# Longer runs of products and reductions, with two units copied away by ScalarE

## What was changed

From the second stage on, batches have eight units (before: four), and the batch behind is summed after the seventh unit of the next. The second and fourth unit of each run are copied from PSUM to `prod` by ScalarE, and VectorE multiplies these in place after the other units of the run. `prod` has 15 places (before 12), `raw` has places for eight groups (before four). From the seventh group of the second stage on, two groups are transposed in one event. GpSimd waits, inside each group, for the landing of the group before; and where a place of `raw` is reused after a double event it waits for a unit of products.

```diff
-PROD_RING = 12
-LAG = 3
-RAW_RING = 4
+PROD_RING = 15
+RAW_RING = 8
-STAGES = (1, 1, 1, 1)
+STAGES = ((1,) * GROUPS, (1,) * 6 + (2,) * 5, (2,) * 8, (2,) * 8)
-BATCH_UNITS = (4, 4, 4, 4)
+BATCH_UNITS = (8, 8)
+FIRST_BATCH_UNITS = (4, 4, 4, 4)
+SPILL_AT = (1, 3)
+PACE = 8
...
 def summed_behind(b):
 
+
     st, first, n = BATCHES[b + 1]
-    return first + min(LAG, n) - 1
+    return first + (n - 2 if n % 4 == 0 else n - 1)
+
+
+def runs():
+
+    out = [[]]
+    for u in range(UNITS):
+        out[-1].append(u)
+        if BATCH_OF[u] and u == summed_behind(BATCH_OF[u] - 1):
+            out.append([])
+    return out
+
+
+def one_factor(u):
+    st = UNIT[u][0]
+    return len({factor_place(st, tile) for x in unit_slots(u) for tile in SLOT[x]}) == 1
+
+
+def spilled_units():
+
+    return [run[i] for run in runs()[1:-1] for i in SPILL_AT if i + KP_RING < len(run)]
+
+
+SPILLED = spilled_units()
+
+DVE_ORDER = [u for run in runs() for u in [u for u in run if u not in SPILLED] + [u for u in run if u in SPILLED]]
+DONE_AT = {u: i + 1 for i, u in enumerate(DVE_ORDER)}
+
+
+def done_through(n):
+
+    return max(DONE_AT[u] for u in range(n))
 
 
...
-TRANSPOSE_AT = [0, 0, 0, 1, 2, 4, 7, 10, 13, 16, 19, 23, 27, 31, 35, 39, 43, 47, 51, 55, 59, 61, 65, 69, 73, 77, 81,
-                85, 89, 93, 97, 101, 105, 109, 113, 117, 121, 123, 127, 131, 135, 139, 143, 147, 151, 155, 159, 163,
-                167, 171, 175, 179, 183, 185, 189, 193, 197, 201, 205, 209, 213, 217, 221, 225]
+TRANSPOSE_AT = [0, 0, 0, 1, 2, 4, 7, 10, 13, 16, 19, 23, 27, 31, 35, 39, 43, 47, 51, 55, 59, 62, 65, 69, 77, 85, 93,
+                101, 109, 117, 124, 131, 139, 147, 155, 163, 171, 179, 186, 193, 201, 209, 217]
 assert len(TRANSPOSE_AT) == len(EVENT)
...
+def gather_unit(r):
+
+
+    if r < RAW_RING:
+        return 0
+    e = EVENT_OF[r - RAW_RING]
+    st, k, n, raws = EVENT[e]
+    return TRANSPOSE_AT[e] + PACE // 2 * (raws.index(r - RAW_RING) + 1) if n == 2 else 0
...
                 if r >= RAW_RING and EVENT_OF[r - RAW_RING] != (EVENT_OF[r - RAW_RING - 1] if r > RAW_RING else None):
                     pool.wait_ge(transposed, EVENT_OF[r - RAW_RING] + 1)
+                if gather_unit(r):
+                    pool.wait_ge(kp_done, gather_unit(r))
                 for i in range(2):
+                    if i and r:
+
+                        pool.wait_ge(raw_in[(r - 1) % RAW_RING], ((r - 1) // RAW_RING + 1) * 4 * 16)
                     for n in range(2):
                         f = 2 * g + n
...
+            def spill(u):
+                act.wait_ge(reduced, BATCH_OF[u - PROD_RING] + 1)
+                act.wait_ge(kp_done, u + 1)
+                nc.scalar.activation(prod[:, u % PROD_RING, :, :], kp[u % KP_RING][:, :, :],
+                                     ACT.Copy).then_inc(spilled, 1)
...
+                if u in SPILLED:
+                    spill(u)
...
-            for u in range(UNITS):
+            summed = 0
+            for u in DVE_ORDER:
...
-                if u >= PROD_RING and BATCH_OF[u - PROD_RING] != BATCH_OF[u - PROD_RING - 1]:
-                    dve.wait_ge(reduced, BATCH_OF[u - PROD_RING] + 1)
+                if u >= PROD_RING and BATCH_OF[u - PROD_RING] >= summed:
+                    summed = BATCH_OF[u - PROD_RING] + 1
+                    dve.wait_ge(reduced, summed)
                 tiles = [tile for x in unit_slots(u) for tile in SLOT[x]]
+                if u in SPILLED:
+                    dve.wait_ge(spilled, SPILLED.index(u) + 1)
+                    columns = prod[:, u % PROD_RING, :, :]
+                else:
+                    dve.wait_ge(kp_done, u + 1)
+                    columns = kp[u % KP_RING]
                 if len({factor_place(st, tile) for tile in tiles}) == 1:
                     wait_factors(st, tiles[:1])
...
-                if u >= KP_RING:
-                    pe.wait_ge(prod_done, u - KP_RING + 1)
+                if u - KP_RING in SPILLED:
+                    pe.wait_ge(spilled, SPILLED.index(u - KP_RING) + 1)
+                elif u >= KP_RING:
+                    pe.wait_ge(prod_done, DONE_AT[u - KP_RING])
...
-                pe.wait_ge(prod_done, first + n)
+                pe.wait_ge(prod_done, done_through(first + n))
```

More of the change, by code:

```diff
@@ L139, in batches @@
             first, end = c, min(c + CHUNK_UNITS, SLOTS // UNIT_SLOTS)
-            for n in BATCH_UNITS:
+            for n in BATCH_UNITS if st else FIRST_BATCH_UNITS:
                 out.append((st, unit_at(st, 0) + first, min(n, end - first)))
@@ L180, in mixed_free @@
               if tile[1][1] is not None and mixed_place(*tile[1]) in places]
-    return max(before) + 1 if before else 0
+    return done_through(max(before) + 1) if before else 0
 def gather_order():
     gathers, events = [], []
-    for st, n in enumerate(STAGES):
-        for k in range(0, GROUPS, n):
+    for st, sizes in enumerate(STAGES):
+        for k, n in zip([sum(sizes[:i]) for i in range(len(sizes))], sizes):
             first = len(gathers)
@@ L308, in pairwise_tower @@
         prod_done = sem("prod_done")
+        spilled = sem("spilled")
         reduced = sem("reduced")
@@ L413, in evacuate @@
                 if st >= 2 and k == 0:
-                    act.wait_ge(prod_done, unit_at(st - 1, 0))
+                    act.wait_ge(prod_done, done_through(unit_at(st - 1, 0)))
                 act.wait_ge(transposed, e + 1)
@@ L494, in _ @@
                 make_hot(i)
-            for u in range(UNITS):
+            summed = 0
+            for u in DVE_ORDER:
                 st, s = UNIT[u]
-                if u < PROD_RING and u % HOT_UNITS == 0:
+                if u < HOT_UNITS * len(LOOKUP) and u % HOT_UNITS == 0:
                     dve.wait_ge(transposed, group_event(0, LOOKUP[u // HOT_UNITS]) + 1)
@@ L507, in _ @@
                     place = factor_place(st, tiles[0])
-                    dve.wait_ge(kp_done, u + 1)
                     nc.vector.tensor_tensor(
                         prod[:, u % PROD_RING, :, :].rearrange("p q (i n) -> p (q i) n", i=UNIT_SLOTS),
-                        kp[u % KP_RING][:, :, :].rearrange("p q (i n) -> p (q i) n", i=UNIT_SLOTS),
+                        columns[:, :, :].rearrange("p q (i n) -> p (q i) n", i=UNIT_SLOTS),
                         pair[:, place:place + 1, :].broadcast_to([P, 2 * UNIT_SLOTS, WIDTH]),
@@ L519, in _ @@
                         last = nc.vector.tensor_tensor(prod[:, u % PROD_RING, :, i * WIDTH:(i + 1) * WIDTH],
-                                                       kp[u % KP_RING][:, :, i * WIDTH:(i + 1) * WIDTH],
+                                                       columns[:, :, i * WIDTH:(i + 1) * WIDTH],
                                                        pair[:, a:b + 1:b - a, :], ALU.mult)
@@ L599, in mlp_step @@
                 if i < KP_RING:
-                    pe.wait_ge(prod_done, UNITS + i - KP_RING + 1)
+                    pe.wait_ge(prod_done, DONE_AT[UNITS + i - KP_RING])
                 else:
```

## The computation

```python
e = jnp.stack([tbl_0[ids[:, 0]], tbl_1[ids[:, 1]], ..., tbl_31[ids[:, 31]]], axis=1)
p = e[:, ROW]                                 # ROW, COL: all pairs of fields
q = e[:, COL]
kp = jnp.einsum('bpj,ipj->bpi', p, kernel)    # kernel: 64 x 496 x 64
z = jnp.sum(kp * q, axis=-1)
h = jnp.concatenate([z, dense_ctx], axis=1)
h = jnp.maximum(h @ W_top1 + b_top1, 0.0)     # 512 x 512
h = jnp.maximum(h @ W_top2 + b_top2, 0.0)     # 512 x 256
y = h @ W_top3
```

## The kernel as it stood

| what | value |
|---|---|
| time, median of 3 (lowest to highest) | 436.92 us (436.76 to 437.66) |
| the profiled execution's own time | 436.89 us |
| its span | 435.1 us |
| TensorE matmul busy | 428.0 us, 98% |
| VectorE busy | 300.2 us, 69% |
| GpSimd busy (to about 330 us) | 232.4 us, 53% |
| ScalarE busy | 71.0 us, 16% |
| chain that ended last | TensorE 88%, GpSimd 7%, issue 2%, DMA 2% |

### One profiled run, no edit

The page is one execution under the profiler, slowest core; times in us unless marked ns, Lnnn a source line. Parts: engine busy times, 40 slices in busy tenths (PEclk is TensorE's granted clock), DMA queues, the critical chain, the costliest instruction groups (busy, mean ns, idle before and its releaser), DMA issues.

```text
span 435.1 us, 10124 instructions
## 1 busy us (share of the span) xinstructions
PE 428.0 (98%) x4308; PEld 285.3 (66%) x4308; DVE 300.2 (69%) x300; ACT 71.0 (16%) x154; POOL 232.4 (53%) x249
## 2 busy tenths in 40 slices
PE   8999899999999999999999999999999999999997
PEld 6665676667667776666767776666667777754442
DVE  4677677787787777787787777787788778850000
ACT  1131111011221101112201110112111010101121
POOL 4777777777777666666766666667666000000000
PEclk9999999999999999999999999999999999999999
DMA  8455354441111111111111111111151000000000
GB/s 245 136 171 137 83 172 129 125 113 27 39 42 28 35 23 24 36 26 23 41 38 24 35 23 26 35 26 38 32 180 35 5 2 14 2 2 1 0 2 0
DMA packets 16514, 23.62 MB, mean 54 GB/s; under 512 B 5779, under 2 KB 9619, under 8 KB 16341
## 3 DMA queue, kind: packets, MB, share of 16 engines
q1 hardware_dynamic: 8080, 14.72, 11.2%
q0 software_dynamic: 7808, 8.01, 9.2%
q10 hardware_dynamic: 580, 0.23, 0.2%
HBM read 20.85 MB, written 0.00 MB: 48 GB/s over the span
## 4 chain that ended last, share of the span: by engine, by line
PE 88%; POOL 7%; issue 2%; DMA 2%; ACT 0%
PE kp L572 48%; PE z_ps L589 25%; POOL raw L399 7%; PE kp L610 6%; PE tr_ps L556 5%; PE kp L616 3%; DMA ids_sb<-in_ids 1%; DMA raw<-in_tbl,ids_sb 1%; PE kp L623 0%; ACT prod L461 0%
## 5 line engine op out<-in xcount | busy, mean ns | idle before, releaser
L509 DVE TENSOR_TENSOR prod<-kp,pair 128x1024 f32<-128x1024 f32 x224 | 260.0, 1217 | 82.2 <-PE kp L572 82.2
L399 POOL DMA_INDIRECT raw<-in_tbl,ids_sb x244 | 231.9, 950 | 104.1 <-issue 64.2
L572 PE MATMUL kp<-pair,k_sb 64*128 64x256 f32 x1984 | 233.6, 384 | 0.0
L572 PEld LDWEIGHTS kp<-pair,k_sb 64*128 64x128 f32 x1984 | 184.5, 186 | 34.9 <-DVE prod L509 6.8
L589 PE MATMUL z_ps<-prod,ones_sel 128*32 128x256 f32 x1984 | 120.3, 382 | 0.0
L589 PEld LDWEIGHTS z_ps<-prod,ones_sel 128*32 128x32 f32 x1984 | 57.9, 109 | 53.2 <-DVE prod L509 14.2
L417 ACT ACTIVATE pair<-tr_ps 128x256 f32<-128x256 f32 x63 | 24.3, 386 | 233.2 <-PE tr_ps L556 222.3
L556 PEld LDWEIGHTS tr_ps<-ident,raw 128*128 128x128 f32 x122 | 12.3, 140 | 27.8 <-issue 27.8
L519 DVE TENSOR_TENSOR prod<-kp,pair 128x512 f32<-128x512 f32 x48 | 30.0, 679 | 0.0
L556 PE MATMUL tr_ps<-ident,raw 128*128 128x128 f32 x122 | 26.5, 299 | 3.2 <-DMA raw<-in_tbl,ids_sb 3.2
L610 PE MATMUL kp<-z_sb,k_sb 128*128 128x512 f32 x64 | 28.0, 595 | 0.0
(11 more groups left out here) (15 smaller groups left out, 20.2 us busy)
## 6 DMA issues: line engine op xcount, KB each, us to landing
k_sb<-in_kd SPq DMA_DIRECT2D x14, 512.0 KB, 3.8
raw<-in_tbl,ids_sb POOLq DMA_INDIRECT x244
pair<-pair SPq DMA_DIRECT2D x32, 64.0 KB
k_sb<-in_small SPq DMA_DIRECT2D x6, 256.0 KB, 5.8
k_sb<-in_w SPq DMA_DIRECT2D x1, 1024.0 KB
hot_ids_sb<-in_hot_ids SPq DMA_DIRECT2D x3, 256.0 KB, 5.4
k_sb<-in_kd SPq DMA_DIRECT2D x3, 256.0 KB, 3.1
z_sb<-in_dense SPq DMA_DIRECT2D x1, 512.0 KB, 3.5
```

The source lines that it names most:

```text
L399: nc.gpsimd.indirect_dma_start(raw[:, r % RAW_RING, i, n, :], None, tables[f], bass.IndirectOffsetOnAxis(ap=ids_sb[:, 2 * b + i, f:f + 1], ...
L509: nc.vector.tensor_tensor(prod[:, u % PROD_RING, :, :].rearrange("p q (i n) -> p (q i) n", i=UNIT_SLOTS), kp[u % KP_RING][:, :, :].rearran ...
L572: last = nc.tensor.matmul(kp[u % KP_RING][:, q, i * WIDTH:(i + 1) * WIDTH], k_sb[rows, x, :], pair[rows, group_place(st, owner // 2), :], ...
```

## Timing with the edit

Run time went down by 1.3%.

The changed kernel takes 430.93 us (median of 9, 429.44 to 434.07) against 436.74 us for the kernel before (median of 10, timed with it). The ratio of the two is estimated at 0.9874, 95% interval [0.9847, 0.9901]: 1.3% faster, inside the predicted range. The profiled execution took 432.24 us with a span of 430.4, so it is 1.3 us longer than the median; before, the span was 435.1.

What follows compares the result with a forecast made beforehand. TensorE was taken as the bound where the change acts. 436.9 - 12 (longer runs) + 1 (gathers before 50 us) + 3 (double events) + 0.5 (held-up copies) gave about 429.5 us, range 424.5 to 435.

Steps and rivals of the forecast that it cites:

- I had forecast 12: TensorE's runs of eight: 11.3 us against 11.77, eight runs in each of three stages, saving about 12 us.
- hold the eighth unit back: VectorE at 1.155 us a unit, TensorE 0.91, three PSUM buffers: the eighth unit would wait about 0.6 us without copies.
- The 0.5 us that I charged for copies held up: ScalarE's copies from PSUM, held up behind its mixing copies: a charge of 0.5 us.
- GpSimd's new wait: GpSimd's wait for the preceding group's landing: 0 to 0.6 us in some groups, about 1 us before 50 us.
- the risk that I named: Double events at units 65 and 69 want four groups within some 10 us; the second comes 2 to 5 us late.
- The charge for unit 69: 3 us charged for GpSimd's lateness at the double events of units 65 and 69.
- My way to 442 us: Landings 4.3 us throughout, 5.7 us a group, unit 69 waits 12, early part loses 5: about 442 us; slower had 0.09.

## Review

### Why the prediction was right

**The main cause.** The kernel became faster, 430.93 us instead of 436.74, because longer runs make TensorE change its kind of work less often, and each change has a fixed cost on the path that sets the end: 16, 32 and 64 product matmuls, counted as rows of the trace, take 1.93, 3.65 and 7.11 us. Eight units took 11.29 us instead of 11.77. From unit 77 to the end the span fell from 298.86 us (435.1 - 136.24) to 289.49 (430.4 - 140.91), 9.4 us. With two groups read without GpSimd, so that no gather came late, unit 77 was reached at 135.60 us, 0.64 before the old kernel, and that still contains a wait for VectorE (1.28 us without a matmul) that makes the run's products 1.55 us longer (8.66 instead of 7.11). The saving is 9.4 + 0.6 + 1.6 = 11.6 us, which is also 24 runs at 0.48; I had forecast 12. (Only the sum is to be read: at unit 77 the old kernel has already summed four units more.) Most of it is the length of the runs, with the copies that make it possible. With batches of four in all stages and everything on the gathers kept, the kernel took 434.40 us, a ratio to the old kernel of 0.9964 against 0.9874 for the whole change, although it waited only 0.74 us at unit 69, where the changed kernel waited 3.90; there eight units took 11.63 us, so the double transposes give 0.14 of the 0.48 us and the length of the run 0.34.

**The copies.** The prediction said that VectorE would hold the eighth unit back by 0.6 us and that two copies by ScalarE remove it. With the copies TensorE has no such wait in the runs of the profile; without them the kernel took 450.18 us and the products of a run 1.0 us longer. The wait was larger than forecast because TensorE asks for the last buffer earlier: its weight loads for that unit begin 5.87 us behind the run's start when nothing holds them, not 6.4 (7 x 0.91), and 7.04 when VectorE does. The copy itself took 1.02 us; I had estimated 1.1 to 1.3. The 0.5 us that I charged for copies held up did not show.

**The gathers before 50 us.** I charged 1 us for GpSimd's new wait there. It was 0.1: the transposes that end GpSimd's hold started at 50.45 us instead of 50.35. GpSimd did pause as I had thought (0.38 and 1.00 us where 0.30 is usual), and the last of these gathers started at 46.49 instead of 45.88; but TensorE was released 3.96 us behind that start instead of 4.47. That so little of the charge came is in part luck: this landing was quicker.

**The gathers at unit 69.** This was the risk that I named, and it came where I put it: TensorE waited 3.90 us for the second group of the event at unit 69; I had charged 3. GpSimd was late by 2.9 us of waits for landings; with these waits taken out the stop was gone and the kernel took 426.62 us. Another 0.9 us is the last gather itself, which took 1.86 us instead of 0.94.

**The step that was mis-sized.** The charge for unit 69 held only the wait. Behind the stop the granted clock was 0.50, and the products of that run took 9.65 us instead of 7.11. The stop cost 6.9 us in all: 14.60 us from unit 69's transposes to the reductions, against 7.70 (0.59 + 7.11) in a run that waits for nothing. Without the late group it is 9.25, because of the wait for VectorE that the stop hides; so the net loss was 5.3 us, where I had charged 3. Filling the stop with matmuls kept the clock at 1.00 and the next products at 7.11 us, so the 2.5 us were the stop's doing. The Trainium skill, "TensorE: Matmul & The Clock Gate", Part 1: The HAM clock gate, says that the array's clock is gated to half after idleness and full again with activity; by that rule, the trace agrees, with 0.50 behind the stop and 1.00 from 133 us on.

**The sum.** In the profiled spans, -11.6 + 6.9 = -4.7 us, which is 435.1 to 430.4; by the medians it is 5.8 us. The forecast was -12 + 4.5 = -7.5, to 429.5; the median came out at 430.93. That it lies so near is in part luck. Without the late group the span was 10.0 us shorter than before (425.1), and my sum without the charge for unit 69 was 10.5; but of the 1.5 us that I charged for the early gathers and for copies held up only 0.1 came, and the wait for VectorE at unit 72, 1.55 us, which I had not foreseen, stood in their place.

**The slower side.** My way to 442 us needed 5.7 us of GpSimd for every group. Only five pauses before 123 us were long, 2.9 us in all, so groups took 5.0 us most of the time.

What stays open: the executions of the changed kernel spread over 4.6 us. The spread goes with the mean granted clock: 0.995 in the fastest (429.44 us), 0.984 in the slowest (434.07), 0.991 or 0.992 in the other seven. So stretches at half clock differ in length or number from one execution to the next. Where they lay, and that the stops before them vary with the landings, was not traced.

### What to carry to other kernels

When TensorE is the bound and its pieces have no gaps, write each piece as a fixed part and a part per matmul; longer runs save the fixed part, provided that another engine can free the PSUM buffers. Before bunching transfers that had been even, follow the producer's lead event by event: GpSimd needed 5.0 us of every 5.88, and had no lead at the first bunch. And price a stop of TensorE with the matmuls behind it: 3.9 us of waiting cost 6.9.

### What the runs showed of the hardware

**Stops and the clock.** In these traces TensorE's clock fell behind stops of 3.90 us (changed kernel, unit 69), 3.08 us (at 35 us, without copies), 2.84 us (at 35 us, without the landing wait) and 2.63 us (unit 69, without copies). Behind stops of 1.97 us (at 34 us, two groups read without GpSimd), 1.34 us (45 us, changed kernel), 0.95 us (before) and 0.74 us (unit 69, runs of four) it did not: the following pieces kept their usual time. Two of these stops in TensorE's timelines, first without copies, then with two groups read without GpSimd; the 32 reduction rows take 3.35 us to the next piece's start behind the first and 1.87 behind the second:

```profile
35.51 0.41 PE L622 MATMUL tr_ps<-ident,raw 128*128 128x128 f32 x2 [3.08 <-DMA raw<-in_tbl,ids_sb]
...
37.06 3.42 PE L657 MATMUL z_ps<-prod,ones_sel 128*32 128x256 f32 x32
```

```profile
34.55 0.41 PE L640 MATMUL tr_ps<-ident,raw 128*128 128x128 f32 x2 [1.97 <-DMA raw<-in_tbl,ids_sb]
...
35.95 1.93 PE L675 MATMUL z_ps<-prod,ones_sel 128*32 128x256 f32 x32
```

**VectorE with two SBUF inputs delays a gather.** The in-place multiply reads `prod` and `pair`, both in SBUF. The timeline of the changed kernel, GpSimd's gathers and VectorE's multiplies:

```profile
249.58 0.94 POOL L451 DMA_INDIRECT raw<-in_tbl,ids_sb  x1 [0.30 <-issue]
...
250.83 1.98 POOL L451 DMA_INDIRECT raw<-in_tbl,ids_sb  x1 [0.30 <-issue]
```

The pair of multiplies began at 249.65 and ended at 252.00, so the second began at about 250.8. The gather that began just before the first took its usual 0.94 us; the one that began with the second took until 252.81, 0.8 us behind the multiplies' end. The gather of 1.86 us at 123.74 also began inside such a multiply (from 123.57), and once in nearly every run of eight there is a longer gather (1.04 to 1.98 us). With no copies, and so no in-place multiplies, no gather from 20 us on took over 1.0 us, and the mean of all gathers was 949 ns instead of 987; the same holds for the kernel with batches of four. The copies themselves do not delay a gather: the one at 244.58 us ran beside a copy of ScalarE (244.59, 1.03 us) and took 0.94. The Trainium skill, "SBUF — State Buffer", Who interferes with whom, says that a VectorE instruction with two SBUF inputs contends with GpSimd's reads, and infers that the writing of descriptors is not held up by it. The first half fits; as for the second, these gathers were held up, and the measurement decides.
